# Attention operands of both units made behind the retention stage, with one norm for two, and one unit's keys stacked from ScalarE's DMA queue

### Which function is being tuned?

```python
# after two retention layers R, which add their own input:
x = layernorm(x + R(x))                        # no gain, no bias, eps 1e-5
# the attention block:
xn = (x - mean(x)) / sqrt(var(x) + 1e-5) * ln_g + ln_b
q, k, v = xn @ wq, xn @ wk, xn @ wv            # 32 heads of 4
p = softmax(q k^T / sqrt(4))
o = (p v) @ wo + x
h = gelu(o @ w1[e] + b1[e])                    # one expert per core
y = h @ w2[e] + b2[e]
return layernorm(x + y)
```

### Which lines change?

- The operands of unit 0 are made in five `prepare` steps that begin with the end of unit 1's retention; those of unit 1 follow in four steps before slot 0, with only its values (step 4) in front of slot 1. Each unit has tiles of its own, and queries and keys have banks and a `left` of their own.
- The variance for the second norm is worked out from the first one's: `var_a = var * (1 + eps) + eps^2`, and its inverse root is applied to the sum itself, so that `xh_a` doesn't wait for `x1`, and the second pair of statistics falls away. The sum with the retention's input is folded into `resb` on GpSimd.
- For unit 0 the six key DMAs are issued by ScalarE, beside SyncE's six for the queries.
- Key part 2 is made by VectorE instead of GpSimd; the multiply of `divide` goes from VectorE to GpSimd; the clearing of `PV_BANK` goes into slot 1; the memsets of unit 1's operand tiles go into the retention's second layer.

```diff
@@ -76,13 +76,14 @@
 F1, F2, SUM, STEPS = 36, (37, 38, 39, 40), 41, 42
...

 LAG = 4
-PREP_PLACE = (1, 1)
-
+
+PREP_AT = 0
+PREP_STEPS = 5
+V_AT = 1

 LEAD = 5
-PREP_AT = 3
-PREP_SLOTS = 9
 MAX_AT = [MT * (g + 1) + 1 for g in range(MAXIMA)]
+MAX_F = 0
 COLLECT_AT = [LEAD + TILES * (h + 1) + 1 for h in range(OURS)]


@@ -110,12 +111,13 @@
     for l in range(LAYERS):
         for s in range(STEPS):
             pieces.append((l * STEPS + s + LAG, ("retention", 1, l, s)))
-    for k in range(PREP_SLOTS):
-        pieces.append((LAYERS * STEPS + PREP_PLACE[0] + k * PREP_PLACE[1], ("prepare", 0, k)))
+    for u in range(UNITS):
+        for k in range(PREP_STEPS - u):
+            pieces.append((LAYERS * STEPS + u * LAG + PREP_AT + k, ("prepare", u, k)))
     pieces = [piece for _, piece in sorted(pieces, key=lambda p: p[0])]
     for i in range(LAST_SLOT):
-        if 0 <= i - PREP_AT < PREP_SLOTS:
-            pieces.append(("prepare", 1, i - PREP_AT))
+        if i == V_AT:
+            pieces.append(("prepare", 1, PREP_STEPS - 1))
         pieces.append(("slot", i))
     return pieces
...
             "an2_half an2_seen an2_stat an2_var an2_root y_ready stored")
@@ -332,7 +330,11 @@

         EXPERT_BANK = [(bank[0], bank[1]), (bank[4], bank[5]), (bank[6], bank[0]), (bank[1], bank[5])]
         OUT_BANK = [PV_BANK, bank[4], bank[6], bank[1]]
-        PREP = (bank[0], SHARED)
+
+        ACT_QUEUE = (0,)
+        QUEUED = [(0,) if u in ACT_QUEUE else (0, 1) for u in range(UNITS)]
+
+        TURNED, QK, VALUES = (bank[2], SHARED), ((bank[0], bank[1]), (bank[4], bank[5])), (PV_BANK, bank[6])

         def chunk(t, c):
             return t[:, c * P:(c + 1) * P]
@@ -379,17 +381,17 @@
             def load(dst, src, done):
                 sp.dma_start(dst, src).then_inc(done, 16)

-            def stack_terms(u, i):
+            def stack_terms(u, q, i):

                 part_of, dst = (Q_PART, K_PART)[i], (q_rows[u], k_rows[u])[i]
-                sp.wait_ge(ones_set, u + 1)
+                if (q, i) == (0, 0):
+                    sp.wait_ge(ones_set, u + 1)
+                    sp.sem_inc(sp_seen, 1)
+                sp.wait_ge(a_part_done[i][q], u + 1)
                 sp.sem_inc(sp_seen, 1)
-                for q in range(PARTS):
-                    sp.wait_ge(a_part_done[i][q], u + 1)
-                    sp.sem_inc(sp_seen, 1)
-                    for t in range(TERMS):
-                        if part_of[t] == q:
-                            sp.dma_start(dst[t::STRIDE], part_a[:, i, q]).then_inc(a_stacked[i], 16)
+                for t in range(TERMS):
+                    if part_of[t] == q:
+                        sp.dma_start(dst[t::STRIDE], part_a[u][:, i, q]).then_inc(a_stacked[u][i], 16)

             def spread_max(g):
...
@@ -568,23 +567,18 @@
                             t.then_inc(f2_mm, 1)

             def prepare(u, k):
-                b = PREP[u]
-                if u > 0 and k in (2, 3, 5, 7):
-                    after_maxima(PREP_AT + k)
+                if k == 1:
+                    pe.wait_ge(xh_done, u + 1)
+                    turn(TURNED[u], lambda c: xh_a[u][:, c], x_turn)
                 if k == 2:
-                    pe.wait_ge(xh_done, u + 1)
-                    turn(b, lambda c: xh_a[:, c], x_turn)
-                if k == 3:
                     if u == 0:
                         pe.wait_ge(loaded[3], 16)
                     pe.wait_ge(hT_done, u + 1)
-                    nc.tensor.matmul(b[:], w["a_wqk"][:, 0], hT_a[:], start=True, stop=True).then_inc(qk_mm[0], 1)
-                if k == 5:
-                    pe.wait_ge(a_part_left[0], u + 1)
-                    nc.tensor.matmul(b[:], w["a_wqk"][:, 1], hT_a[:], start=True, stop=True).then_inc(qk_mm[1], 1)
-                if k == 7:
-                    pe.wait_ge(a_part_left[1], u + 1)
-                    project(b, hT_a, w["a_wv"], av_mm)
+                    for i in range(2):
+                        nc.tensor.matmul(QK[u][i][:], w["a_wqk"][:, i], hT_a[u][:], start=True, stop=True
+                                         ).then_inc(qk_mm[i], 1)
+                if k == 4:
+                    project(VALUES[u], hT_a[u], w["a_wv"], av_mm)

             def after_maxima(i):
...
@@ -609,11 +601,12 @@
                 u, s, t = where(a)
                 n = a * QUADS + j
                 if (s, t, j) == (0, 0, 0):
-                    pe.wait_ge(a_stacked[0], (u + 1) * (16 * TERMS))
-                    pe.wait_ge(a_stacked[1], (u + 1) * (16 * TERMS))
+                    for done in a_stacked[u]:
+                        pe.wait_ge(done, 16 * TERMS)
                     if u == 0:
-                        pe.wait_ge(x1_ready, UNITS)
-                        pe.wait_ge(av_ready, 1)
+                        for done in a_part_left:
+                            pe.wait_ge(done, 1)
+                        pe.wait_ge(hT_done, 1)
                 if n >= len(A_BANK):
                     pe.wait_ge(a_max, n - len(A_BANK) + 1)

@@ -630,6 +623,10 @@
                 n = T * QUADS + f
                 if f == 0 and T % MT == 0:
                     pe.wait_ge(m_in, (T // MT + 1) * 16)
+                if n == 0:
+                    for done in a_part_left:
+                        pe.wait_ge(done, UNITS)
+                    pe.wait_ge(av_ready, UNITS)
                 if n >= 3:
                     pe.wait_ge(b_exp, n - 2)
...
@@ -814,27 +809,36 @@
                         nc.scalar.activation(hidden[u][:, f], B(u, F_BANK[f])[:], ACT.Gelu,
                                              bias=w["b1"][:, l, f:f + 1]).then_inc(gelu_done, 1)

+            def stack_keys(u, q):
+                act.wait_ge(a_part_done[1][q], u + 1)
+                for t in range(TERMS):
+                    if K_PART[t] == q:
+                        nc.scalar.dma_start(k_rows[u][t::STRIDE], part_a[u][:, 1, q]).then_inc(a_stacked[u][1], 16)
+
             def prepare(u, k):
+                if k == 1:
+                    act.wait_ge(x_turn, u + 1)
+                    nc.scalar.activation(hT_a[u][:], TURNED[u][:], ACT.Identity, scale=w["a_ln"][:, 0:1],
+                                         bias=w["a_ln"][:, 1:2]).then_inc(hT_done, 1)
                 if k == 2:
-                    act.wait_ge(x_turn, u + 1)
-                    nc.scalar.activation(hT_a[:], PREP[u][:], ACT.Identity, scale=w["a_ln"][:, 0:1],
-                                         bias=w["a_ln"][:, 1:2]).then_inc(hT_done, 1)
-                for i in range(2):
-                    if k == 3 + 2 * i:
-                        if u > 0 and i == 0:
-                            for done in a_stacked:
-                                act.wait_ge(done, u * (16 * TERMS))
+                    for i in range(2):
                         act.wait_ge(qk_mm[i], u + 1)
-                        nc.scalar.activation(part_a[:, i, 0], PREP[u][:], ACT.Copy).then_inc(a_part_done[i][0], 1)
-                    if k == 4 + 2 * i:
+                        nc.scalar.activation(part_a[u][:, i, 0], QK[u][i][:], ACT.Copy).then_inc(a_part_done[i][0], 1)
+                if k == 3:
+                    for i in range(2):
                         act.wait_ge(a_part_left[i], u + 1)
-                        nc.scalar.activation(part_a[:, i, 1], left[:], ACT.Copy).then_inc(a_part_done[i][1], 1)
-                if k == 7:
+                        nc.scalar.activation(part_a[u][:, i, 1], (left, left_k)[i][u][:], ACT.Copy
+                                             ).then_inc(a_part_done[i][1], 1)
+                if k == 4:
                     act.wait_ge(ones_set, u + 1)
                     act.wait_ge(av_mm, u + 1)
                     nc.scalar.activation(v_ones[u][:, :, :, 0:AE],
-                                         PREP[u][:].rearrange("p (c h d) -> p c h d", c=NC, d=AE), ACT.Copy
+                                         VALUES[u][:].rearrange("p (c h d) -> p c h d", c=NC, d=AE), ACT.Copy
                                          ).then_inc(av_ready, 1)
+                if u in ACT_QUEUE and k in (2, 3, 4):
+                    if k == 2:
+                        act.wait_ge(ones_set, u + 1)
+                    stack_keys(u, k - 2)

             def keep_max(g):
...
@@ -927,21 +930,24 @@
                 if s == TURN_2:

                     pool.wait_ge(n2_done, n)
-                    nc.gpsimd.tensor_tensor(resb[u][:], res[u][:],
-                                            w["b2"][:, l].unsqueeze(1).to_broadcast([P, NC, D]), ALU.add
-                                            ).then_inc(resb_done, 1)
+                    b2 = w["b2"][:, l].unsqueeze(1).to_broadcast([P, NC, D])
+                    if l < LAYERS - 1:
+                        nc.gpsimd.tensor_tensor(resb[u][:], res[u][:], b2, ALU.add).then_inc(resb_done, 1)
+                    else:
+
+                        nc.gpsimd.tensor_tensor(resb[u][:], res[u][:], b2, ALU.add).then_inc(resb_part, 1)
```

(134 more changed lines are left out.)

### Where does the old version spend its time?

How to read it: one execution, slowest core, us unless ns; L and a number is a source line. 1 busy time by engine, 2 the same in 40 slices (tenths; PEclk the granted TensorE clock), 3 DMA queues, 4 the chain that set the end, 5 groups by cost and what they waited for, 6 DMA issues and landing times.

```text
span 304.4 us, 5265 instructions; the slowest of 8 cores (299.2 to 304.4 us)
## 1 busy us (share of the span) xinstructions
PE 248.0 (81%) x2010; PEld 135.8 (45%) x2010; DVE 184.0 (60%) x412; ACT 136.7 (45%) x263; POOL 63.1 (21%) x124
## 2 busy tenths in 40 slices
PE   0679998499699996699455779799998998999792
PEld 0335776367445785467221132243333332244592
DVE  1495855642376855535626957559999997620125
ACT  1131216143122124145130047669997995876740
POOL 4550000331100000331348411211212121210013
PEclk9997999589779999589755555769999997899998
DMA  7920000000000000000051003120100100110002
GB/s 150 295 119 0 3 2 0 0 2 0 0 1 0 2 3 0 0 2 0 0 158 48 3 3 107 52 56 6 27 18 4 30 15 2 20 23 0 1 3 69
DMA packets 6553, 9.35 MB, mean 31 GB/s; under 512 B 896, under 2 KB 5760, under 8 KB 6400
## 3 DMA queue, kind: packets, MB, share of 16 engines
q1 hardware_dynamic: 6528, 9.01, 11.1%
HBM read 4.29 MB, written 0.52 MB: 16 GB/s over the span
## 4 chain that ended last, share of the span: by engine, by line
PE 54%; DVE 27%; ACT 6%; issue 4%; DMA 3%; SPq 2%; POOL 2%; POOLq 0%; DVEq 0%; ACTq 0%
DVE mx L1110 12%; PE bank L658 7%; PE bank L502 6%; PE bank L641 6%; PE bank L465 5%; PE bank L453 5%; PE bank L558 4%; PE bank L565 3%; PE bank L487 3%; DMA pack<-first 2%; SPq L392 2%; DVE xh_a L178 2%; PE bank L704 2%; ACT prob_a L850 2%; PE bank L482 2%
## 5 line engine op out<-in xcount | busy, mean ns | idle before, releaser
L1110 DVE TENSOR_REDUCE mx<-bank 128x2 f32<-128x512 f32 x128 | 79.2, 682 | 21.9 <-PE bank L624 21.5
L850 ACT ACTIVATE prob_a<-bank 128x512 f32<-128x512 f32 x128 | 67.6, 616 | 9.2 <-PE bank L641 8.9
L624 PE MATMUL bank<-k_rows,q_rows 32*128 32x256 bf16 x256 | 48.7, 323 | 6.3 <-DMA k_rows<-part_a 3.3
L658 PE MATMUL bank<-prob_a,v_ones 128*8 128x256 f32 x512 | 43.5, 416 | 0.2
L641 PE MATMUL bank<-q_rows,k_rows 32*128 32x256 bf16 x256 | 38.7, 299 | 5.5 <-DVE mx L1110 4.6
L641 PEld LDWEIGHTS bank<-q_rows,k_rows 32*128 32x128 bf16 x256 | 11.6, 94 | 38.7 <-ACT prob_a L850 27.8
L1052 DVE TENSOR_TENSOR scratch<-bank,pack 128x512 f32<-128x512 f32 x32 | 20.2, 683 | 11.6 <-PE bank L453 11.4
L170 POOL TENSOR_TENSOR var<-mv,eps 128x4 f32<-128x4 f32 x10 | 2.0, 199 | 112.9 <-DVE mv L163 112.9
L624 PEld LDWEIGHTS bank<-k_rows,q_rows 32*128 32x128 bf16 x256 | 16.0, 102 | 14.8 <-DVE mx L1110 10.1
L482 PE MATMUL bank<-pack,xh_a 128*128 128x128 f32 x24 | 5.7, 383 | 15.7 <-DVE xh_a L178 15.7
L814 ACT ACTIVATE scratch<-bank,pack 128x512 f32<-128x512 f32 x16 | 11.0, 687 | 16.1 <-PE bank L558 16.1
(11 more groups left out here) (134 smaller groups left out, 378.9 us busy)
## 6 DMA issues: line engine op xcount, KB each, us to landing
q_rows<-part_a SPq DMA_DIRECT2D x12, 128.0 KB, 2.3
k_rows<-part_a SPq DMA_DIRECT2D x12, 128.0 KB, 2.4
pack<-third SPq DMA_DIRECT2D x1, 1286.0 KB, 14.0
pack<-fourth SPq DMA_DIRECT2D x1, 909.0 KB, 15.7
pack<-second SPq DMA_DIRECT2D x1, 901.0 KB, 10.9
pack<-first SPq DMA_DIRECT2D x1, 580.0 KB, 6.8
x<-x SPq DMA_DIRECT2D x2, 256.0 KB, 5.1
out<-y_s SPq DMA_DIRECT2D x4, 128.0 KB, 1.8
```

Source lines behind the costliest of these rows:

```text
L624: m = nc.tensor.matmul(A_BANK[(a * QUADS + j) % 3][:, i * L:(i + 1) * L], head(q_rows[u], j)[:, t, q0:q0 + P], head(k_rows[u], j)[:, t, s ...
L658: m = nc.tensor.matmul(PV_BANK[32 * j:32 * j + VW, (T % 2) * L:(T % 2 + 1) * L], v_ones[u][:, 2 * s + k, QUADS * t + j], prob_a[T % 2][:, ...
L850: nc.scalar.activation(prob_a[T % 2][:, b_head(f)].rearrange("p k q -> p (k q)"), B_BANK[n % 3][:], ACT.Exp, scale=AE ** -0.5).then_inc(b_ ...
L1110: nc.vector.tensor_reduce(mx[a // TILES][:, :, a % TILES, j], A_BANK[(a * QUADS + j) % 3][:].rearrange("p (q k) -> p q k", q=2), AX.X, ALU ...
```

### How long did it take before?

| | |
|---|---|
| median of 3 runs | 305.6 us (305.12 to 305.84) |
| the profiled execution | 306.16 us |
| its span on the slowest core (core 5) | 304.4 us |
| spans of the 8 cores | 299.2 to 304.4 us |
| PE (TensorE) busy | 248.0 us, 81% |
| DVE (VectorE) busy | 184.0 us, 60% |
| ACT (ScalarE) busy | 136.7 us, 45% |
| POOL (GpSimd) busy | 63.1 us, 21% |
| mean granted TensorE clock, core 5 | 0.851 |

### What was expected?

VectorE's row maxima were taken to set the attention stage's pace, some 2.5 us a slot. The sum was 305.6 minus 12, or 293.6 us; with 1.4 us taken off the gain it came to 295 us, range 290.5 to 300.

### Faster or slower?

Change in run time: -3.2%.

The changed kernel takes 295.85 us (median of 4 runs, 294.37 to 297.19) against 305.51 us before (median of 4 runs): a ratio of 0.9683, 95% interval 0.9635 to 0.9731. In some executions of either kernel the cores of one die, or of both, show a lower granted clock and take some per cent longer; all ratios here are of executions without that. The profiled execution took 295.81 us, with a span of 294.0 us on its slowest core (core 2) and 287.3 to 294.0 us over the eight.

The account below looks back on a forecast made before the run.

Parts of the forecast that it names:

- What held the slots back: In the slots: TensorE's in-order work at a clock near 0.5, with a 2.08 us projection, leaves VectorE idle 2.83 us.
- The size in the slots: Attention slots: the 44 us that 46 maxima took become 30 to 34, a gain of 10 to 14 us.
- The stage ahead of the slots: Before slot 0: the first maximum near 162.5 us, against 162.70 us before, give or take 2.
- the balance near zero: Before the slots: unit 0's shorter chain about offsets unit 1's transposes, projections and splits now ahead of slot 0.
- the second norm falls away: Unit 0's chain: it loses its second statistics (0.81 us for the first part); its apply moves up about 4 us.
- keys are issued beside queries: Unit 0's DMAs before slot 0: keys issue beside queries instead of behind them, a gain without a size of its own.
- the two chains' overlap: Before slot 0: unit 1's transposes, two projections of about 2 us each and three splits now come ahead of it.
- The step that missed: On GpSimd: its longer work hides, so it was given no cost.
- The strongest way to the other side: Before and in the first slots: first maximum 8 us later, clock staying 0.50, time 307 us; chance of slower 0.05.

### Why was the prediction right?

**The main cause.** The kernel became faster because the first slots no longer carry the making of unit 1's operands. The stretch from the first maximum to the last fell from 100.7 to 86.2 us (medians of eight cores), while the stage that makes the operands ahead of the slots did not grow: 16.2 us for both units, where unit 0 alone took 17.3. (The change shortened unit 0's own chain too: with unit 1's operands left out of the changed kernel the stage took 11.7 us, so the 5.6 us saved there paid for the 4.5 us that unit 1 added.) Leaving unit 1's operands out of the kernel before, and nothing else, brings the same stretch to 86.9 us and the time to 0.9588 (0.9534 to 0.9642) of the kernel before. Against the 14.5 us stand 1.8 us that the retention lost and 1.5 us in the tail. The 14.5 us of the maxima and the 1.1 us of the operands, less 1.8 and 1.5, are 12.3 us; the runs show 9.7 us. They go by the slowest core: in the profiled run of the changed kernel its retention ended 3.5 us after the median, in that of the kernel before 1.5 us after it, and the two slowest spans differ by 10.4 us. That the time came within 0.9 us of the 295 us forecast is in part luck: the slots and the stage ahead of them gave 15.6 us where about 12 had been counted, and the retention and the tail, which the forecast put at nothing, took 3.3 back.

**What held the slots back.** The prediction named TensorE's order and the low clock: a projection of 2.08 us and waits on splits in the middle of slots. That is borne out for the larger part: VectorE's idle time ended by TensorE inside the slots was 15.5 us before and 5.1 us after, and 5.0 us in the kernel before without unit 1's steps. It named nothing else, but VectorE's own instructions for unit 1 (statistics, apply, two splits) took 3.7 us of the slots as well, and they went too. TensorE's order and the clock hang together: with the steps away the granted clock reached 0.98 from 180 to 190 us, where it was 0.50 before. The Trainium skill says in "TensorE: Matmul & The Clock Gate", section "What's actually happening", that throttled is the default state and activity releases it; the two runs agree, as TensorE was busy 9.8 of the 10 us ahead of that stretch in the one with the higher clock, and 6.3 in the other. How much of the 13.8 us the lower clock cost by itself, no run tells.

**The size in the slots.** Forecast was that the 46 maxima which took 44 us in the kernel before would take 30 to 34 us. In the changed kernel's core 1, 44 maxima fall in the 30 us from 162 to 192 us, so 46 take about 31. The first 20 of them take some 13.6 us there, where 13.5 had been put, and the other 26 some 17.3, where 16 to 20 had been put. The term holds.

**The stage ahead of the slots.** Forecast was a first maximum near 162.5 us, give or take 2, from a shorter chain for unit 0 and a longer one for unit 1. The median is 162.2 us (161.3 before); on the slowest core it was 165.5 us. The stage itself became 1.1 us shorter and began 1.8 us later. So the balance near zero came out right, and its reasons in part:

- That the second norm falls away was counted for unit 0 only. It matters more for unit 1, whose chain slot 0 waits for, and for TensorE's order. With the second statistics put back, the first maximum came 6.0 us later behind the last sum, that sum came 2.9 us later, and the kernel took 1.5% (4.7 us) more.
- That keys are issued beside queries was counted as a gain. With all twelve DMAs of a unit on one queue the first maximum came 15.7 to 16.2 us behind the last sum, and 16.2 to 16.4 us with two queues: in this stage the term gave nothing. The times, 0.9747 (0.9693 to 0.9802) of the time before against 0.9683 (0.9635 to 0.9731), don't tell the two apart.
- The tiles and banks of each unit's own were named only through the two chains' overlap. With the steps of the kernel before merely moved ahead of slot 0, one after the other in one bank, the stage took 34.6 us, of which 7.2 us was a collision with memsets, and the kernel was 1.4% slower than before. Of the 11.2 us that then remain against the changed kernel's 16.2, the second norm accounts for up to 6.0 (the run with it put back); how the rest divides between own tiles and banks and the fewer, earlier steps no run shows.

**The step that missed.** That GpSimd's longer work would hide was wrong. The memsets of unit 1's tiles, which the change put into the second retention layer, run beside VectorE's apply of a norm and stretch it from 1.11 us to between 3.7 and 4.0 us, on all eight cores. Held back by one wait, they cost nothing that shows, and the kernel took 0.9571 (0.9541 to 0.9602) of the time before, 3.4 us less than the changed kernel. So the change was worth some 13 us and gave 3 of them away.

**The strongest way to the other side.** The prediction feared a first maximum 8 us later and a clock at 0.50 through the first full slots, so that the kernel would take 307 us, from unit 1's projections at the lower clock, ScalarE held up by its own DMA issues, and VectorE's splits. All three are there, and with the rest of unit 1's chain they cost this stage 4.5 us, less than the 5.6 us that unit 0's shorter chain had freed. The projections take 3.57 to 3.78 us instead of 1.96. ScalarE's three issues, 2.04 us, hold up unit 0's splits, but not unit 1's chain: its apply begins 6.4 us behind its sum on core 5, and 6.3 us with all DMAs on SyncE's queue. VectorE's splits put the first maximum 2.9 us behind slot 0's first scores. The clock did stay at 0.50 through the first full slots, from 170 to 185 us on the slowest core, with the first maximum at 165.5. With unit 1's operands left out of the changed kernel it stayed as low for as long: 0.50 up to 180 us on core 1, with the first maximum at 156.7. So it isn't the operands that keep it there.

**The tail.** The 1.5 us there were not in the prediction. On core 6 of the changed kernel, where the tail takes 44.0 us, the granted clock is 0.50 from 265 to 270 us, and on cores 0 and 4, where it takes 40.1 us, it is 1.00 there. The row of core 6, with the clock in the third column from the end:

```profile
265.00:270.00 5.00, 5.00 (x31) 3.50 (x30) 0.00 (x0) 0.38 (x1) 0.00 (x0) 0.50 0.00 0
```

In the kernel before, a stretch of 0.50 fell between 255 and 260 us on the slowest core, inside the slots. That this low stretch moved into the tail is what the rows show; no run tested why.

### What carries over to other kernels?

Work that is inserted into a paced pipeline can cost more than its own time when it makes an in-order engine wait in the middle of a slot: here 3.7 us of VectorE's own instructions and the waits around them cost 13.8 us. So price it by a run that leaves it out. Moving it ahead paid where it overlapped the chain that was already there, with buffers of its own, two banks and one norm less; moved as it was, with shared buffers and one step after the other, it made this kernel slower. Look at what a "hidden" memset runs beside: the place, not the length, decided whether it cost 3 us or nothing.

### What did the hardware show that was not expected?

A GpSimd memset slows some of VectorE's instructions many times over, and others not at all. Four applies with per-partition scalars, SBUF to SBUF, take 1.11 us alone, 3.66 to 4.01 us beside part of the memsets, and 8.34 us when the memsets cover them; the memsets take 3.51 us each either way. Four masks that read one operand from PSUM take 2.48 us with and without them. The Trainium skill says in "GPSIMD Engine Reference", section "Specifications", that GpSimd's SBUF interfaces are shared with VectorE, with contention for VectorE instructions in a 2-port performance mode or with two SBUF inputs. The untouched masks, with one SBUF input, agree with that; whether the slowed applies run in such a mode no row here shows. For two SBUF inputs there is one row: VectorE's split, which reads `left_k` and `part_a`, took 0.88 us beside GpSimd's split from 163.88 to 165.03 us, and 0.69 us for unit 0. A GpSimd split slows an apply too: unit 1's apply for `x` took 1.94 us beside one of 1.20 us, and 1.11 us for unit 0.

A second DMA queue brought nothing measurable here. In the changed kernel unit 0's key DMAs landed 3.2 us after their issue from ScalarE's queue, and unit 1's 2.4 us after theirs from SyncE's; with all of them on SyncE's queue both took 2.3 to 2.4 us. "DMA: Bandwidth & Descriptors" in the Trainium skill, section "Queues, rings and completion order", says that both queues use rings on the same 16 DMA engines, which agrees with it.
